# A transformer layer with ternary weights: another order of loads and units in stage one, a shorter lead of the maxima, and transposes on VectorE in stage three

**Profiler page.** One profiled execution on the slowest core, in us unless ns is written; L12 is line 12 of the kernel. 1 busy time (PEld: TensorE's weight loads), 2 busy tenths in 40 slices (PEclk: granted clock), 3 DMA queues, 4 the chain that ended last, 5 costly groups with the idle time before them and its releaser, 6 DMA issues.

```text
span 2127.9 us, 37321 instructions; the slowest of 8 cores (2107.9 to 2127.9 us)
## 1 busy us (share of the span) xinstructions
PE 1872.2 (88%) x9856; PEld 924.3 (43%) x9856; DVE 1500.3 (71%) x2558; ACT 996.6 (47%) x1847; POOL 670.9 (32%) x1079
## 2 busy tenths in 40 slices
PE   1599999589899889899999996699999999999997
PEld 0255555234454444444454442244444444444443
DVE  4478887699898789889999980465556665555553
ACT  1034432357788778888787776031122212221221
POOL 1200010045575665666666667100000000000000
PEclk9799999799999999999999998799999999999999
DMA  9477872633646444553424224222222222232111
GB/s 220 128 229 239 250 231 100 115 109 115 155 140 148 134 130 139 145 134 118 109 87 124 74 61 100 74 49 65 51 50 63 52 57 58 50 70 50 35 35 50
DMA packets 212361, 230.97 MB, mean 109 GB/s; under 512 B 146922, under 2 KB 167914, under 8 KB 202948
## 3 DMA queue, kind: packets, MB, share of 16 engines
q1 hardware_dynamic: 172500, 106.80, 20.9%
q10 hardware_dynamic: 23424, 63.06, 9.9%
q0 software_dynamic: 16240, 58.72, 9.7%
HBM read 177.81 MB, written 33.95 MB: 100 GB/s over the span
## 4 chain that ended last, share of the span: by engine, by line
PE 65%; DVE 12%; DVEq 9%; DMA 6%; issue 5%; ACT 1%; ACTq 1%; POOL 1%; POOLq 0%; SPq 0%
PE lp L1353 12%; PE dp L1367 10%; PE acc L1306 9%; PE mp L1266 8%; PE sp L1284 8%; PE pj L1176 7%; DVE mc L983 5%; PE pj L1216 5%; PE cp L1338 3%; DMA wb<-wdt 2%; DVEq L1054 2%; DVEq L1025 1%; DVEq L1041 1%; DVE tri L995 1%; PE mp L1270 1%
## 5 line engine op out<-in xcount | busy, mean ns | idle before, releaser
L983 DVE TENSOR_REDUCE mc<-mp 128x1 f32<-128x512 f32 (+1 forms) x1152 | 697.4, 655 | 77.3 <-PE mp L1266 38.4
L812 ACT ACTIVATE pt<-sp 128x512 bf16<-128x512 f32 (+3 forms) x1280 | 639.5, 532 | 176.7 <-PE sp L1284 62.3
L1266 PE MATMUL mp<-kT,qT 128*128 128x512 bf16 (+1 forms) x1152 | 419.2, 375 | 66.1 <-DVE mc L983 48.8
L1306 PE MATMUL acc<-pt,vP 128*128 128x512 bf16 (+3 forms) x1280 | 447.8, 351 | 27.0 <-ACT pt L812 24.9
L1284 PE MATMUL sp<-qT,kT 128*128 128x512 bf16 (+3 forms) x1280 | 445.2, 352 | 4.4 <-DVE qT L976 4.3
L828 ACT ACTIVATE sgb<-lp,sgu 128x512 f32<-128x512 f32 x128 | 87.8, 687 | 480.1 <-PE lp L1353 480.1
L1353 PE MATMUL lp<-wgS,xqT 128*128 128x512 fp8e4 x1024 | 245.7, 383 | 37.3 <-DVE hbuf L1097 30.5
L1097 DVE SCALAR_TENSOR_TENSOR hbuf<-lp,sgu,sgb 128x512 f32<-128x512 f32 x128 | 95.7, 749 | 251.2 <-PE lp L1353 250.7
L1353 PE MATMUL lp<-wuS,xqT 128*128 128x512 fp8e4 x1024 | 244.4, 382 | 0.0
L1367 PE MATMUL dp<-wdS,hqT 128*128 128x512 fp8e4 x1024 | 225.7, 381 | 4.8 <-DVE outb L1086 4.8
L565 POOL TENSOR_SCALAR rs<-mv 128x1 f32<-128x1 f32 x32 | 7.1, 222 | 633.2 <-DVE mv L1026 633.2
(11 more groups left out here) (110 smaller groups left out, 2034.8 us busy)
## 6 DMA issues: line engine op xcount, KB each, us to landing
xin<-xp SPq DMA_DIRECT2D x32, 512.0 KB, 6.2
wt<-wgt ACTq DMA_DIRECT2D x16, 1024.0 KB, 8.0
wt<-wgt POOLq DMA_DIRECT2D x16, 1024.0 KB, 6.1
wb<-wdt ACTq DMA_DIRECT2D x64, 256.0 KB, 3.7
wt<-wut POOLq DMA_DIRECT2D x16, 1024.0 KB, 6.5
wt<-wdt POOLq DMA_DIRECT2D x16, 1024.0 KB, 5.8
v<-vst ACTq DMA_DIRECT2D x32, 260.0 KB, 3.1
vP<-v SPq DMA_DIRECT2D x8, 1040.0 KB, 13.3
```

The lines of the kernel that those rows point to most:

```text
L812: e.activation(pt[:, u % 6 * 512 + o:u % 6 * 512 + 512], sp[:, u % 3 * 512 + o:u % 3 * 512 + 512], AF.Exp, scale=0.125).then_inc(s_exp, 1)
L983: e.reduce_max(mc[:, j * 8 + c:j * 8 + c + 1], mp[n % 3][:, 0:w], axis=AX).then_inc(v_m, 1)
L1266: x = e.matmul(mp[n % 3][:, 0:w], q[:, i * 128:(i + 1) * 128], k[:, c * 512:c * 512 + w], start=True, stop=not last)
L1306: x = e.matmul(acc[:, ao + o:ao + 512], vP[h // 2 % 2][:, vo:vo + 128], pt[:, po + o:po + 512], start=(kb == 0), stop=(kb == 8 * s_ + 7))
```

**Old kernel.**

| what | us |
|---|---|
| median of 3 runs | 2130.61 (2123.09 to 2132.28) |
| profiled execution, slowest core's time | 2129.41 |
| its span in the profile | 2127.9 |
| TensorE busy | 1872.2 (88%) |
| VectorE busy | 1500.3 (71%) |
| ScalarE busy | 996.6 (47%) |
| GpSimd busy | 670.9 (32%) |
| issue of one table copy on ScalarE's queue (at 44.10) | 0.60 |
| TensorE waiting for ctxS at the end of stage two | 28.0 |
| TensorE's gate and up waiting for hbuf, 17 times | 30.5 |

**Reference program.**

```python
def attn(x, wqkv, wo):                       # x is layer-normalised, 4 x 4096 x 1024, 16 heads of 64
    q, k, v = split(x @ wqkv)
    q, k = rope(q), rope(k)
    p = softmax(q @ k.T / 8 + causal)
    return (p @ v) @ wo
def bitlinear(x, w):                         # both quantised
    s = 127 / clip(max(abs(x), axis=-1), 1e-5)
    t = 1 / clip(mean(abs(w)), 1e-5)
    return (clip(round(x * s)) / s) @ (clip(round(w * t), -1, 1) / t).T
def ffn(x): return bitlinear(silu(bitlinear(x, w_gate)) * bitlinear(x, w_up), w_down)   # inner 4096
x = x + layernorm(attn(layernorm(x)))
x = x + layernorm(ffn(layernorm(x)))
```

**Modification.** Stage one: the spreading of the tables moves from ScalarE's queue to SyncE's, a quarter of it at the start and the other three quarters at the end of chunk 0; the second table is computed after the first four tiles are normalised; GpSimd's clearing of kT and qT comes after 20 tiles' norms and not after 4; the last chunk takes its units as K, Q, V for each of the four groups, and the first head's keys and queries are loaded as soon as group 0 of it is stored. ScalarE sums 32 weight tiles there and not 24. Stage two: the maxima lead by 0.62 of a head and not by a whole one, and 64 quarter tiles of weights are summed, 40 in head 0 and the rest one per 8 blocks, with three buffers and not two. Stage three: VectorE transposes 32 by 32 blocks, plain copies put the blocks into place, and TensorE reads its stationary tiles with a step of 8 or 32 elements. The rows of the FFN's weights are permuted on the host to fit.

```diff
+LAST = [(kind, j) for j in range(4) for kind in "KQV"]
 def units(c):
-    return LATER if c else FIRST
+    return FIRST if c == 0 else LATER if c < NCH - 1 else LAST
...
+LEAD = 0.62
...
     h, s_, kb = key_block(u)
...
-        a, b, r0, k = blocks_at(h + 1), blocks_at(h + 2), 0, NB
-    done = (COST[u % NB] - COST[r0]) / (COST[r0 + k] - COST[r0])
-    return a + int((b - a) * done)
+    done = COST[u % NB] / COST[NB]
+    if h > 0:
+        return min(int(NM * (h + LEAD + done)), len(M_ORDER))
+    a, r0, k = rows_at(0, s_), 4 * s_ * (s_ + 1), 8 * s_ + 8
+    b = rows_at(0, s_ + 1) if s_ < 3 else int(NM * (1 + LEAD))
+    return a + int((b - a) * (COST[u] - COST[r0]) / (COST[r0 + k] - COST[r0]))
...
# SyncE, stage one
+        def spread_tables(g):
+            for i, t_s in ((0, sinT), (1, cosT)):
+                for j in range(4):
+                    e.dma_start(t_s[j * 32:j * 32 + 32, g * 1024:(g + 1) * 1024],
...
         for t in range(8):
             load_x(t)
+        e.wait_ge(s_tab, 2)
+        spread_tables(0)
...
+            if c == 0 and r >= 5:
+                spread_tables(r - 4)
...
+        for n in range(8 * (NCH - 1), 8 * NCH):
+            store_rot(n)
+            if n % 8 == 5:
+                e.wait_ge(g_kb, 1)
+                e.wait_ge(d_ks[0], 16 * (2 * NCH - 1))
+                e.wait_ge(d_ks[1], 16 * (2 * NCH - 1))
+                load_kq(0)
...
# ScalarE, stage two
-            if u % 8 == 1 and u // 8 < NWB:
-                piece_sum(u // 8)
+            if u < NB and u % 2 == 1:
+                piece_sum(u // 2)
+            elif u % 8 == 1 and NB // 2 + (u - NB) // 8 < NWB:
+                piece_sum(NB // 2 + (u - NB) // 8)
...
# VectorE, stage three: front3, then h_quant
-            e.tensor_scalar(xq[:], zb[:], MAGIC, None,
-                            ALU.subtract).then_inc(v_xq, 1)
+            e.tensor_scalar(xq[:], zb[:], MAGIC, None, ALU.subtract)
+            e.drain()
+            for b in range(4):
+                t = e.transpose(
+                    bass.AP(xqs, b * 256, [[2048, 128], [1, 8], [8, 32]]),
+                    xq[:, b * 256:b * 256 + 256])
+            t.then_inc(v_xq, 1)
+            e.drain()
...
-                e.tensor_scalar(hq[:, qh * 1024:(qh + 1) * 1024],
-                                hbuf[:, qh * 1024:(qh + 1) * 1024],
-                                MAGIC, None, ALU.subtract).then_inc(v_hq, 1)
-            e.drain()
+                e.tensor_scalar(xq[:], hbuf[:, qh * 1024:(qh + 1) * 1024],
+                                MAGIC, None, ALU.subtract)
+                e.drain()
+                e.transpose(
+                    bass.AP(hqs, qh * 1024, [[4096, 128], [1, 32], [32, 32]]),
+                    xq[:]).then_inc(v_hq, 1)
+                e.drain()
...
# SyncE, stage three: 16 copies for each tile's xqT (here) and 16 for its hqT
-                e.dma_start_transpose(
-                    bass.AP(xqT, (j % 2) * 1024,
-                            [[2048, 128], [128, 8], [1, 128]]),
-                    xq[:]).then_inc(d_xqT, 16)
+                for a in range(4):
+                    for b in range(4):
+                        o = (j % 2) * 1024 + a * 256
+                        e.dma_start(xqT[b * 32:b * 32 + 32, o:o + 256],
+                                    xqs[a * 32:a * 32 + 32, b * 256:b * 256 + 256]
+                                    ).then_inc(d_xqT, 16)
...
# TensorE: gate_up's stationary tile, then down's
-                            xqT[:, xo:xo + 128],
+                            bass.AP(xqT, xo, [[2048, 128], [8, 128]]),
...
-                        dp[:, ni * 512:(ni + 1) * 512], hqT[:, ho:ho + 128],
+                        dp[:, ni * 512:(ni + 1) * 512],
+                        bass.AP(hqT, ho, [[8192, 128], [32, 128]]),
```

More of the change, by code:

```diff
@@ L26 @@
 NWT = 48
-NWA = 24
+NWA = 32
+WSUM = (1, 5, 7, 8, 10)
 NWB = 4 * (NWT - NWA)
@@ L33, with rotations @@
 LATER = [(kind, j) for j in range(4) for kind in "KV"] + [("Q", j) for j in range(4)]
+LAST = [(kind, j) for j in range(4) for kind in "KQV"]
 def units(c):
-    return LATER if c else FIRST
+    return FIRST if c == 0 else LATER if c < NCH - 1 else LAST
+def rotations(c):
+    return [u for u in units(c) if u[0] != "V"]
 def slot_of(c, kind, j):
@@ L136, in build_nc @@
     rl_h = nc.dram_tensor("rl", [H, NT], F32, kind="Internal")
-    ws_h = nc.dram_tensor("ws", [128, 3], F32, kind="Internal")
+    ws_h = nc.dram_tensor("ws", [128, 2], F32, kind="Internal")
     ctx_h = nc.dram_tensor("ctx", [128, 8 * NT], BF16, kind="Internal")
@@ L171, in build_nc @@
     wpt = sbuf(es, "wpt", [128, 4], F32)
-    wal = sbuf(es, "wal", [128, 3 * 128], F32)
+    wal = sbuf(es, "wal", [128, 2 * 128], F32)
     wtot = sbuf(es, "wtot", [128, 4], F32)
@@ L223, in build_nc @@
     rg = sbuf(esB, "rg", [128, 2 * 16], F32)
-    wb = sbuf(esB, "wb", [128, 2 * 512], F32)
+    wb = sbuf(esB, "wb", [128, 3 * 512], F32)
     rb = sbuf(esB, "rb", [64, NT], F32)
@@ L228, in build_nc @@
     nm = sbuf(esB, "nm", [128, 4], F32)
-    tri = sbuf(esB, "tri", [128, 4 * 66], BF16)
+    tri = sbuf(esB, "tri", [128, 4 * 2], BF16)
     esB.close()
@@ L235, in build_nc @@
     x1b = sbuf(esC, "x1b", [128, 4 * 1024], F32)
-    zb = sbuf(esC, "zb", [128, 1024], F32)
+    esZ = ExitStack()
+    zb = sbuf(esZ, "zb", [128, 1024], F32)
+    esZ.close()
+    xqs = sbuf(esC, "xqs", [128, 2048], BF16)
     xq = sbuf(esC, "xq_s", [128, 1024], BF16)
@@ L240, in build_nc @@
     hbuf = sbuf(esC, "hbuf", [128, 4096], F32)
-    hq = sbuf(esC, "hq", [128, 4096], BF16)
+    hqs = sbuf(esC, "hqs", [128, 4096], BF16)
     hqT = sbuf(esC, "hqT", [128, 2 * 4096], BF16)
@@ L279, in build_nc @@
     d_lg = [sem("d_lg0"), sem("d_lg1")]
-    d_wb = [sem("d_wb0"), sem("d_wb1")]
+    d_wb = [sem("d_wb%d" % i) for i in range(3)]
     d_wp = sem("d_wp")
@@ L375, in store_rot @@
         def store_rot(n):
-            c, r = divmod(n, 8)
-            g, p = r % 4, n % 4
+            c, p = n // 8, n % 4
+            kind, g = rotations(c)[n % 8]
             e.wait_ge(v_rot, n + 1)
-            if r < 4:
+            if kind == "K":
                 dst = bass.AP(kt_h, g * 256 * S + c * 512,
@@ L388, in store_rot @@
             e.dma_start(dst, src).then_inc(d_ks[p], 16)
+        def spread_tables(g):
+            for i, t_s in ((0, sinT), (1, cosT)):
+                for j in range(4):
+                    e.dma_start(t_s[j * 32:j * 32 + 32,
+                                    g * 1024:(g + 1) * 1024],
+                                tab[g * 32:g * 32 + 32,
+                                    i * 1024:(i + 1) * 1024]
+                                ).then_inc(d_tab[g], 16)
         for t in range(8):
             load_x(t)
+        e.wait_ge(s_tab, 2)
+        spread_tables(0)
         e.dma_start(msk[:], mask_h.ap()).then_inc(d_msk, 16)
[L393 to L401, removed]
+        for n in range(8 * (NCH - 1)):
+            c, r = divmod(n, 8)
+            store_rot(n)
+            if r < 4 and c + 2 < NCH:
+                load_x(4 * (c + 2) + r)
+            if c == 0 and r >= 5:
+                spread_tables(r - 4)
         def load_kq(h):
@@ L444, in scale_sums @@
             e.wait_ge(v_wsum, n + 1)
-            e.dma_start(ws_h.ap(), wpt[:, 0:3]
+            k = 2 - n
+            e.dma_start(bass.AP(ws_h, 0, [[k, 128], [1, k]]), wpt[:, 2 * n:2 * n + k]
                         ).then_inc(d_wp, 16)
             e.wait_ge(d_wp, 16 * (n + 1))
-            e.dma_start(wal[:], bass.AP(ws_h, 0, [[0, 128], [1, 384]])
+            e.dma_start(wal[:, 0:128 * k], bass.AP(ws_h, 0, [[0, 128], [1, 128 * k]])
                         ).then_inc(d_wa, 16)
@@ L466, in store_ctx @@
                         cn[:]).then_inc(d_ctx, 16)
-        e.wait_ge(g_kb, 1)
-        load_kq(0)
+        for n in range(8 * (NCH - 1), 8 * NCH):
+            store_rot(n)
+            if n % 8 == 5:
[3 more added lines that the diff above has]
+                load_kq(0)
         e.wait_ge(t_q, 4 * NCH)
+        e.wait_ge(t_k, 4 * NCH)
         load_kq(1)
+        for p in range(4):
+            e.wait_ge(d_ks[p], 16 * 2 * NCH)
         e.wait_ge(d_vs[0], 16 * 2 * NCH)
@@ L482, in program_sync @@
                 spread(h - 1)
[L483 to L486, removed]
             sums(h, 1)
@@ L490, in program_sync @@
             sums(h, 2)
+            if h == 4:
+                scale_sums(1)
             sums(h, 3)
@@ L538, in program_sync @@
                     e.wait_ge(v_hq, 4 * i + qh + 1)
[L539 to L542, removed]
+                    for a in range(4):
+                        o = (i % 2) * 4096 + a * 1024
+                        e.dma_start(hqT[qh * 32:qh * 32 + 32, o:o + 1024],
+                                    hqs[a * 32:a * 32 + 32,
+                                        qh * 1024:(qh + 1) * 1024]
+                                    ).then_inc(d_hqT, 16)
         e.wait_ge(d_out[0], 16 * 8)
@@ L574, in program_gpsimd @@
```

(125 more changed lines are left out.)

**Forecast.** Each stage has its own limit: TensorE waiting for the tables, VectorE's maxima in head 0, VectorE's row of jobs in stage three. Sum -25 - 17 - 26 + 38 = -30 gave 2101 us, range 2062 to 2150.

**After the run.** Run time went up by 10.7%.

The changed kernel took 2352.91 us (median of 4) against 2126.85 for the kernel before: ratio 1.1072, 95% interval 1.1012 to 1.1131, 226 us slower.

What follows compares the result with a forecast made beforehand.

Steps and rivals of the forecast that it cites:

- The four new transposes cover 1024 elements, which the reduction does in 1.22.: Stage three, VectorE's row: four transposes priced at 1.22 us as the reduction; with drains 2 us a tile, 30 in all.
- The transposes of h hide behind down.: Stage three: VectorE's transposes of h run while TensorE does down, so no loss was counted for them.
- The rest of stage three.: Stage three: 2 us a tile, 30 for 15 tiles, plus 8 once for the sixteen copies of the first tile; 38 lost.
- Stage one and the way into stage two, 42 us.: Chunk 0 ends about 25 us earlier, loads of x and projection weights limiting; about 17 of 22.0 us between stages go.
- Stage two, 26 us.: Head 0 loses 20 us of maxima to the last head; 18 counted, and 8 for weight sums no longer holding later heads.
- The strongest way to the other side,: Stage three: stepped stationary tiles load slowly, 30 ns each, 92 us, time about 2193; slower by over 0.5%: 0.18.

**Why the prediction was wrong.**

The prediction was 2101 us, 2062 to 2150: 25 and 17 us to gain in stage one and on the way out of it, 26 in stage two, 38 to lose in stage three. The main cause of the measured loss of 226 us is the stepped write of VectorE's transposes in stage three. A transpose of 1024 bf16 elements that writes with a step of 32 elements took 4.68 us, and one of 256 with a step of 8 took 1.50. With their results written in a row they took 1.245 and 0.40, and the kernel 2156.3 us and not 2352.9. As a ratio to the kernel before, that is 1.0116 where the change has 1.1072.

- *"The four new transposes cover 1024 elements, which the reduction does in 1.22."* This is the step that failed. The place was right: the transposes of x stand in VectorE's row of jobs on which gate and up wait. But I took their price from an operation that reads in a row and writes one column, and left out what the write's step does. As written, the four took 5.8 us (4 times 1.451, the mean), and TensorE's wait behind them grew by 5.0 us a tile, where 2 were forecast. In a row they took 1.6, and the wait grew by 1.8 (3.75 us, before 1.93). With the two terms that follow, a tile cost 14.3 us more.
- *"The transposes of h hide behind down."* This failed by the same price. Four of 4.74 us, with the subtractions between, held VectorE from 1813.7 to 1841.2, 27.5 us with the maximum ahead of them. TensorE had down (13.8), an output projection (3.5) and two chunks (6.9) to do meanwhile, 24.2 us, then stood still for 5.3. With the write in a row the same four hid, and with stepped copies of 2.47 us as well.
- *TensorE's clock* was not in the sum. In the changed kernel the granted clock was 0.75 from 1803 to 1813, right after 7.0 us in which TensorE stood still, and 1.00 from 1813 to 1834, where it worked without a stop. The clock's levels are 2.4 and 1.2 GHz, so part of those first matmuls ran at the lower one. The slower first matmuls cost 4.0 of the 14.3 us a tile. With the write in a row the clock was 0.81 from 1859.5 to 1868.3, right after the stop of 3.75 us, and 32 matmuls took 8.79 us, not 6.92.
- *The rest of stage three.* I had 30 us for the tiles and 8 for the sixteen copies of the first one. With the write in a row stage three still cost 63 us more than the old one (ratio to before 1.0116, against 0.9819 with the old stage three put back and all else changed). A tile took 50.5 us, 3.5 more than before and not 2: about half is the wait, which was forecast, the rest the clock. The first tile's gate and up began 31.5 us after its output projection, and 23.0 with the old stage three, so those 8 were right.
- *Stage one and the way into stage two, 42 us.* This held: the first maxima came 39.4 us earlier in the mean of the cores. On the cores shown the projections ended 27.5 us earlier (342.3, before 369.8) and the way to the first maxima became 13.7 us shorter (1.9, before 15.5). The forecast took the end of the projections as 364.6, where the chain of waits leaves TensorE; it worked on to 369.8. What came next was not the loads of x, as forecast: TensorE's longest stop in chunk 0's projections, 8.2 us, was still for VectorE's first rotation, which began as the tables landed at 43.0. Chunk 0's queries began 37 us earlier, and some 10 of these were lost in later chunks, 6 of them in waits for ScalarE.
- *Stage two, 26 us.* This failed too. Stage two, from the first maxima to the first output projection, took 949.8 us in the mean of the cores, where it had taken 941.8. I counted 18 us for the maxima moved out of head 0 into the last head, 8 for weight sums that no longer hold up the later heads, and nothing for the 40 weight sums put into head 0. On ScalarE these took 34 us (26.0 and 8.0) and waited 27.1 for their loads, in between the exponentials. With the sums spread again, one per 8 blocks, and stage three as before, the kernel took 2080.9 us, 12 less than with stage three as before alone, and stage two 934.4. Head 0 then took 92.1 us in the mean of the cores, 12.7 less than before the change. The last head took 44.8 (before 40.0), so the maxima put there were not free, and heads 2 to 14 gained only 3 us together. What bounds head 0 after that stays open.
- *The strongest way to the other side,* slow loads of the stationary tiles, fell though the time did go to that side. The loads took 143 ns in place of 98, but 64 matmuls of down still took 13.81 us, 216 ns each: loads of this length stay hidden behind the matmuls.

The Trainium skill, "Advanced Engine Details and Errata", section SBUF Cachelines, says that SBUF has lines of 16 bytes, that at least two accesses to a line are needed to hide its latency, and that an access to a new line each time is penalised. A step of 8 bf16 elements is one such line, one of 32 is four. The trace agrees with a penalty: the transposes took 3.7 and 3.8 times as long as in a row, nearly the same for both steps. That the lines are the reason isn't shown, as no run has a step that stays within a line.

**What to carry to other kernels.**

Price a layout change on VectorE by its write pattern, not by its element count: a bf16 transpose that writes every 8th or 32nd element cost 3.7 to 3.8 times what it costs in a row, so before a step is moved into the write, ask whether the reader can take it. TensorE's stepped stationary loads here cost nothing that showed, but no run has the whole step in the reader and the elements in the right order. Work that hides behind another engine needs its length compared with that engine's stretch: at 1.2 and 2.5 us a piece it hid, at 4.7 it did not. When work is moved out of one stretch, add up what else was moved in: the head that was relieved of maxima was given 40 sums with loads to wait for, and the last head, which took the maxima, grew by 4.8 us.

**What the runs showed of the hardware that was not expected.**

- VectorE's transpose of 128 x 1024 bf16: 1.245 us written in a row, 4.68 written with a step of 32 elements. A plain copy with the same stepped write: 2.47. For 128 x 256 with a step of 8: 0.40 in a row, 1.50, and 0.95 for the copy.
- A stationary tile read with a step of 8 or 32 bf16 elements loads in 143 to 144 ns (median), one in a row in 98, and matmuls of 512 columns at full clock keep 216 ns each.
- In the changed kernel a stop of 7.0 us was followed by a granted clock of 0.75 over the next 10 us, one of 5.3 us by 0.91 over the next 20. With the write in a row, stops of 3.74 us came out differently from tile to tile: the first eight matmuls behind them took between 1.92 and 3.61 us.
